# Order of paired waits, one matmul moved by one place, and identity products at three more places, in a fused scan and feed-forward kernel

**Profiler page.** The page is one execution under the profiler, slowest core; times in us unless marked ns, Lnnn a source line. Parts: engine busy times, 40 slices in busy tenths (PEclk is TensorE's granted clock), DMA queues, the critical chain, the costliest instruction groups (busy, mean ns, idle before and its releaser), DMA issues.

```text
span 1263.1 us, 28684 instructions
## 1 busy us (share of the span) xinstructions
PE 949.7 (75%) x7122; PEld 846.5 (67%) x7122; DVE 1204.3 (95%) x6183; ACT 861.4 (68%) x2792; POOL 1001.7 (79%) x2107
## 2 busy tenths in 40 slices
PE   5677777777777777777777777777777777777787
PEld 4576666666666666666666666666666666666687
DVE  5999999999999999999999999999999999999961
ACT  4676677777777777777777777777777777776642
POOL 3789888888888888888888888888888888877752
PEclk9999999999999999999999999999999999999999
DMA  2411111111111101111110111110111111011000
GB/s 66 152 34 30 33 35 35 20 21 37 33 35 37 24 22 32 35 34 37 36 22 19 37 33 36 36 28 19 30 34 35 36 37 20 19 34 32 5 10 7
DMA packets 163127, 41.55 MB, mean 33 GB/s; under 512 B 135313, under 2 KB 152977, under 8 KB 162961
## 3 DMA queue, kind: packets, MB, share of 16 engines
q1 hardware_dynamic: 162112, 39.64, 14.4%
q10 hardware_dynamic: 848, 0.07, 0.1%
HBM read 28.46 MB, written 9.11 MB: 30 GB/s over the span
## 4 chain that ended last, share of the span: by engine, by line
DVE 85%; issue 8%; PE 4%; ACT 1%; POOL 1%; DMA 0%; ACTq 0%; SPq 0%; POOLq 0%
DVE Pk L904 19%; DVE S L935 19%; DVE delta L910 16%; DVE PS L918 10%; DVE PS L926 8%; DVE cst L963 3%; DVE gate_t L980 2%; DVE shift L971 1%; DVE bo L955 1%; DVE cmv L967 1%; PE PS L1278 1%; DVE PS L948 1%; DVE xpT L990 1%; PE PS L1363 1%; PE PS L1311 1%
## 5 line engine op out<-in xcount | busy, mean ns | idle before, releaser
L466 POOL TENSOR_TENSOR bS<-S,vb_ring 128x96 f32<-128x96 f32 x1022 | 414.9, 406 | 198.3 <-DVE S L935 195.9
L630 ACT ACTIVATE PS<-PS 128x96 f32<-128x96 f32 (+1 forms) x1024 | 267.8, 262 | 302.8 <-PE PS L1267 169.3
L625 ACT ACTIVATE G<-S,r_ring 128x96 f32<-128x96 f32 (+1 forms) x1024 | 406.7, 397 | 42.1
L1267 PE MATMUL PS<-bS,ident 128*128 128x96 f32 x1024 | 222.1, 299 | 262.3 <-DVE PS L918 256.2
L1267 PEld LDWEIGHTS PS<-bS,ident 128*128 128x128 f32 x1024 | 153.1, 189 | 344.2 <-POOL bS L466 309.1
L457 POOL TENSOR_TENSOR Pq<-S,q_ring 128x256 f32<-128x256 f32 x512 | 376.4, 735 | 0.7 <-DVE S L935 0.7
L935 DVE SCALAR_TENSOR_TENSOR S<-PS,r_ring,G 128x96 f32<-128x96 f32 (+1 forms) x1024 | 350.3, 342 | 2.4 <-ACT PS L630 2.3
L1278 PE MATMUL PS<-Pq,ident 128*128 128x128 f32 x2048 | 280.3, 281 | 31.2 <-POOL Pq L457 31.2
L918 DVE TENSOR_TENSOR PS<-delta,PS 128x96 f32<-128x96 f32 (+1 forms) x1024 | 293.9, 287 | 1.3
L904 DVE TENSOR_TENSOR Pk<-S,PS 128x96 f32<-128x96 f32 (+1 forms) x1024 | 287.3, 281 | 2.8 <-POOL Pk L447 0.7
L910 DVE TENSOR_REDUCE delta<-Pk 128x3 f32<-128x99 f32 (+1 forms) x1024 | 288.1, 281 | 1.4
(11 more groups left out here) (118 smaller groups left out, 1179.3 us busy)
## 6 DMA issues: line engine op xcount, KB each, us to landing
q_ring<-q_scratch SPq DMA_DIRECT2D x32, 256.0 KB
kn_ring<-kn_scratch SPq DMA_DIRECT2D x32, 256.0 KB, 3.0
vb_scratch<-vb_st SPq DMA_DIRECT2D x32, 128.0 KB, 4.9
vb_ring<-vb_scratch SPq DMA_DIRECT2D x32, 128.0 KB, 2.1
bo_own<-bo SPq DMA_DIRECT2D x252, 8.0 KB, 1.9
x_in<-x_dram SPq DMA_DIRECT2D x32, 64.0 KB
kn_scratch<-kn_st SPq DMA_DIRECT2D x126, 16.0 KB
out_dram<-o_st SPq DMA_DIRECT2D x31, 64.0 KB
```

The costliest lines, as they stand in the source:

```text
L466: nc.gpsimd.tensor_tensor(bS[:, HALF[h]], S[:, (g - 1) % SR, HALF[h]], vb_ring[:, c % 2, 1, HALF[h], s].unsqueeze(2).to_broadcast([P, ROWS ...
L625: nc.scalar.activation(G[:, HALF[h]], S[:, (g - 1) % SR, HALF[h]], ACT.Copy, scale=r_ring[:, c % 2, 1, s:s + 1]).then_inc(G_ready[h], 1)
L630: nc.scalar.activation(U[h], pre[h], ACT.Tanh).then_inc(U_ready[h], 1)
L1267: nc.tensor.matmul(PS[:, A, 0:ROWS[0] * N], ident[:, :], bS[:, HALF[0]].rearrange("p i j -> p (i j)"), start=False, stop=True, skip_group_ ...
```

**Starting point.**

- time, median of 3 runs: 1265.05 us (1262.69 to 1265.13)
- the profiled execution's own time: 1264.94 us
- its span: 1263.1 us
- mean granted TensorE clock: 0.995
- VectorE busy: 1204.3 us (95%)
- GpSimd busy: 1001.7 us (79%)
- TensorE matmul busy: 949.7 us (75%)
- ScalarE busy: 861.4 us (68%)
- chain that ended last: DVE 85%, issue 8%, PE 4%

**Task.**

```python
def step(S, inp):                       # 512 steps, one after the other
    logits_t, k_t, v_t, beta_t, q_t = inp
    ...                                 # uw: softmax weights of the best 2 of 4 blocks
    kn = k_t / (norm(k_t) + 1e-6)
    delta = v_t - einsum('bnij,bnj->bni', S, kn)
    outer = delta[..., :, None] * kn[..., None, :]
    S_upd = tanh(beta_t[..., None] * S + outer)
    S_new = (1 - w) * S + w * S_upd
    Sq = einsum('bnij,bj->bni', S_new, q_t)
    block_out = Sq * (Sq * sigmoid(Sq))
    return S_new, einsum('bn,bnd->bd', sm, block_out)
...
h = silu(tlin(x, w1, s1)) * tlin(x, w2, s2)
h = gelu(tlin(h, h1, s)); h = gelu(tlin(h, h2, s)); out = tlin(h, w3, s3)
...
x = x + layernorm(attn(layernorm(x)))
x = x + layernorm(ffn(layernorm(x)))
```

**Modification.** The waits of several instructions change places; in the scan, TensorE's add waits for the outer product first and for the decayed state second. One of the 16 matmuls of the first hidden layer moves from place 10 to place 9. Identity products are added at place 0 of turns 1 and 2 and at place 9 of turns NC - 2 and NC - 1 (30 and 31).

```diff
-            def norm_apply(n, dst, src, ready, c):
+            def norm_apply(n, dst, src, ready, c, free=None, count=0):
                 act.wait_ge(shift_ready[n], c + 1)
+                if free is not None:
+                    act.wait_ge(free, count)
                 nc.scalar.activation(dst, src, ACT.Identity, bias=shift[:, n:n + 1], scale=crs[:, n:n + 1]
                                      ).then_inc(ready, 1)
...
-            def copy_x1nT(c):
+            def copy_x1nT(c, last=False):
                 act.wait_ge(x1nT_psum, c + 1)
+                if last:
+                    act.wait_ge(gate_psum, c)
+                    act.wait_ge(up_psum, c)
...
-            def gelu(dst, psum, ready, c):
+            def gelu(dst, psum, ready, c, used=None):
                 act.wait_ge(psum, c + 1)
+                if used is not None:
+                    act.wait_ge(used, c)
...
             def y_norm_last(c):
-                act.wait_ge(x1_ready, c)
-                norm_apply(NORM_Y, yn[:, :], tile_of(Y_BANK[c], 0), yn_ready, c)
+                norm_apply(NORM_Y, yn[:, :], tile_of(Y_BANK[c], 0), yn_ready, c, x1_ready, c)
...
             def gelu1_last(c):
-                act.wait_ge(h2_psum, c)
-                gelu(g1, h1_psum, g1_ready, c)
+                gelu(g1, h1_psum, g1_ready, c, h2_psum)
 
             def gelu2_last(c):
-                act.wait_ge(o_psum, c)
-                gelu(g2, h2_psum, g2_ready, c)
+                gelu(g2, h2_psum, g2_ready, c, o_psum)
 
             def o_norm_last(c):
-                act.wait_ge(o_staged, c)
                 if c < NC - 1:
-                    norm_apply(NORM_O, on[:, :], tile_of(DOWN_BANK[c], 0), on_ready, c)
+                    norm_apply(NORM_O, on[:, :], tile_of(DOWN_BANK[c], 0), on_ready, c, o_staged, c)
                 else:
                     act.wait_ge(shift_ready[NORM_IN], NC + 1)
+                    act.wait_ge(o_staged, c)
...
             def add_decayed(g):
 
+
+                pe.wait_ge(outer_ready[0], g + 1)
                 pe.wait_ge(bS_ready[0], g + 1)
-                pe.wait_ge(outer_ready[0], g + 1)
...
-            H1_AT = {6: (0, 3), 7: (3, 6), 8: (6, 11), 9: (11, 14), 10: (14, 16)}
+            H1_AT = {6: (0, 3), 7: (3, 6), 8: (6, 11), 9: (11, 15), 10: (15, 16)}
...
-            STAND_IN_AT = {-1: (15,), 0: range(CH), 1: range(6, 16), 2: range(6, 14), 3: (10,)}
+            STAND_IN_AT = {-1: (15,), 0: range(CH), 1: range(6, 16), 2: range(6, 14), 3: (10,), NC - 2: (9,), NC - 1: (9,)}
 
             def stand_in(n, k):
                 bank = F
                 if k == 3:
                     bank = SQ
                     pe.wait_ge(bo_ready, 2 * k)
+                elif k >= NC - 2:
+                    bank = Z
+                    pe.wait_ge(yn_ready, k - 1)
+                    pe.wait_ge(r_staged, NC)
                 for i in range(n):
-                    nc.tensor.matmul(tile_of(bank, i % MH), ident[:, :], ident[:, :], start=True, stop=True, skip_group_check=True)
+                    nc.tensor.matmul(tile_of(bank, 3 if k >= NC - 2 else i % MH), ident[:, :], ident[:, :], start=True, stop=True, skip_group_check=True)
...
+                if k in (1, 2) and p == 0:
+
+                    stand_in(6, 1)
                 if real(k - 1) and p in SUM_Q_AT:
                     sum_q(k - 1, *SUM_Q_AT[p])
...
             def hidden1_last(c, n0, n1):
-                hidden_last(h1, u, u_ready, h1_psum, c, n0, n1)
+                hidden_last(h1, u, (u_ready[1], u_ready[0]), h1_psum, c, n0, n1)
```

More of the change, by code:

```diff
@@ L762, in y_norm_last @@
             def y_norm_last(c):
-                act.wait_ge(x1_ready, c)
-                norm_apply(NORM_Y, yn[:, :], tile_of(Y_BANK[c], 0), yn_ready, c)
+                norm_apply(NORM_Y, yn[:, :], tile_of(Y_BANK[c], 0), yn_ready, c, x1_ready, c)
             def x1_norm_last(c):
-                act.wait_ge(x1nT_psum, c)
-                norm_apply(NORM_X1, x1n[:, :], x1[:, c % X1R], x1n_ready, c)
+                norm_apply(NORM_X1, x1n[:, :], x1[:, c % X1R], x1n_ready, c, x1nT_psum, c)
             def copy_x1nT_last(c):
-                act.wait_ge(gate_psum, c)
-                act.wait_ge(up_psum, c)
-                copy_x1nT(c)
+                copy_x1nT(c, True)
             def gelu1_last(c):
-                act.wait_ge(h2_psum, c)
-                gelu(g1, h1_psum, g1_ready, c)
+                gelu(g1, h1_psum, g1_ready, c, h2_psum)
             def gelu2_last(c):
-                act.wait_ge(o_psum, c)
-                gelu(g2, h2_psum, g2_ready, c)
+                gelu(g2, h2_psum, g2_ready, c, o_psum)
             def o_norm_last(c):
-                act.wait_ge(o_staged, c)
                 if c < NC - 1:
-                    norm_apply(NORM_O, on[:, :], tile_of(DOWN_BANK[c], 0), on_ready, c)
+                    norm_apply(NORM_O, on[:, :], tile_of(DOWN_BANK[c], 0), on_ready, c, o_staged, c)
                 else:
                     act.wait_ge(shift_ready[NORM_IN], NC + 1)
+                    act.wait_ge(o_staged, c)
                     nc.scalar.activation(on[:, :], tile_of(DOWN_BANK[c], 0), ACT.Identity, bias=shift[:, NORM_IN:NORM_IN + 1],
```

**Estimate beforehand.** VectorE was taken to set the scan's pace, about 2.32 us per step. 1265.05 - 1.7 (clock falls) + 0.1 (tail) gave some 1263.4, put at 1263.2 because falls cost slightly more than visible waits; range 1261.4 to 1265.0 us.

**After the run.** Change in run time: -0.26%.

The changed kernel took 1260.87 us (median of 13 runs, 1259.82 to 1261.98) against 1264.69 us (1261.94 to 1265.86) for the kernel before in runs beside it: ratio 0.9974, 95% interval 0.9966 to 0.9983, so 0.26% faster, 0.17% at the least; the two medians themselves are 3.8 us apart.

What follows compares the result with a forecast made beforehand.

Steps and rivals of the forecast that it cites:

- The likeliest outcome: Whole kernel: time within 0.2% of the kernel before, chance 0.58; faster by over 0.2% had 0.34, slower 0.08.
- The wait order of the scan's add: TensorE's add in the scan: swapping its two waits touches 0.11 us before the weight load, only adds slack; 0 for 512 steps.
- The moved matmul: First hidden layer, matmul moved to place 9: about 0.11 us out of the way of the down product.
- The clock in turn 30: Turn 30, near 1167 us: identity products at place 9 keep TensorE's clock up, returning VectorE's 1.25 us wait for the down product.
- The clock near the start: Turn 1, near 64 us: identity products at place 0 keep TensorE's clock up, returning VectorE's 0.47 us wait for the tanh.
- The tail: After the scan: y and x1 norms gain, last two gelus and output norm lose; 2 x 0.07 - 3 x 0.07, about +0.1 us.
- The way to slower: Scan's add: late wait as own instruction delays weight load 0.07 us, 0.04 covered; 15 us, 1280; chance of slower 0.08.

**Why the forecast had the sign and about half of the size.**

The forecast was 1263.2 us, 1.9 us off 1265.05; measured was a ratio of 0.9974, which is 3.3 us off (the medians of the 13 runs each are 3.8 us apart). The likeliest outcome was given as "within 0.2%", with 0.58, and the time moved 0.26%, which had been given 0.34. The forecast range was 1261.4 to 1265.0 us: 0.9974 of 1265.05 is 1261.8 and lies in it, the measured median itself, 1260.87 us, lies 0.5 us below it. The main causes of the gain are two of about equal size: 1.8 us from VectorE's statistics of the down product no longer waiting, 0.065 us in each of 28 turns, and some 1.3 us from TensorE's clock not falling to half in turn 30. (A turn is one chunk of 16 steps, at places 0 to 15.) The forecast had the second of them and not the first. Its other gain, 0.47 us near the start, did not show either, so the sign rests on the one term at turn 30, and the forecast fell short because of a term that it put at nothing.

**The wait order of the scan's add: the step that failed.** The forecast counted 0 for 512 steps, since the add's result, by way of the tanh, met a busy VectorE with about 0.04 us to spare. For that chain it was right: the weight load starts 0.05 us behind the outer product in place of 0.12 (medians), the tanh ends 0.13 us before the blend in place of 0.07, and the 15 other places keep their mean of 2.32 us. What it missed is that the add is the head of everything TensorE does in a step, and at place 10 something else hangs on that: the down product, which VectorE's statistics read at the start of the next step. They began 0.05 us late in each turn from 4 on, and the step that starts at place 10 took 2.404 us. With the wait order alone put into the kernel before, that step fell to 2.340 us, and the kernel took 1263.9 us against 1265.3. So the term that was put at 0 is 28 x 0.065 = 1.8 us.

**The moved matmul: the same step missed.** The forecast gave it only the place in turn 30, and 0.11 us there, which is the time of one instruction. A float32 matmul of the program appears as two, so the edit takes two out from in front of the down product, which then starts 0.51 us behind the add in place of 0.74, so 0.23 us earlier, and it does so in every turn from 4 on. Alone it too brought the step of place 10 to 2.338 us and the kernel to 1263.4 us against 1265.3. The two edits are each enough, and their gains do not add: the changed kernel, which has both, takes 2.339 us for that step. In turn 30 the moved matmul alone did not help: where the clock fell with it in place, the turn took 39.0 us in two traces, against 38.5 in the two without it.

**The clock in turn 30: mechanism and size right.** The forecast read 1.25 us of VectorE idle at turn 30 and took the fall for the cause. That step fell from 3.72 to 2.34 us, of which 0.065 is the point above, so 1.3 us. With all the new identity products taken out of the changed kernel turn 30 took 38.98 us again, and 37.08 with them; put alone into the kernel before they gave 37.20 and 1264.0 us against 1265.3. Without those at turns 30 and 31 the clock fell in turn 30 in four of five traces and stayed up in one, so what they are worth in a median is less than what they are worth in an execution with the fall: with only this later pair taken out the median rose from 0.9974 to 0.9978 of the kernel before, which the interval does not resolve, while the ten runs split into five of 1260.14 to 1260.94 us with a mean clock of 0.997 to 0.999 and five of 1262.09 to 1263.77 us with 0.993 to 0.995. Of the products at turn 30 and at turn 31, which matter was not tried.

**The clock near the start: not settled.** The forecast gave the identity products in turns 1 and 2 0.47 us. In the changed kernel the clock did not fall in turn 1 but at place 8 of turn 0, where it cost 0.42 us. With those products alone taken out, the clock fell in turn 1, turns 0 and 1 were 0.4 us longer without the first step, and the ratio was 0.9973 in place of 0.9974, no difference. Which place falls goes with the length of the first step, and that with the moment at which the clock first rises: 22.2 to 22.3 us into the span in the three traces with a fall in turn 0, 22.9 to 24.6 us in the other five. With the products of turns 1 and 2 or those of turns 30 and 31 out the loss was 0.0004 of the time at most, with both out 0.0018, on another chip, and the intervals reach 0.001 to either side. How the gain is shared between the two pairs stays open, and what the products of turns 1 and 2 are worth in the median lies below what these runs resolve. In the pair of traces compared, turns 0 and 1 gave 0.1 us without the first step, in place of the 0.47 that was forecast.

**The tail: right.** The forecast had 0.07 us gained at each of two norms and 0.07 lost at each of the last two gelus and the last norm, about +0.1 us in sum. The tail, from the start of the last add to the end, grew from 47.28 to 47.34 us. The four traces with the new order there have 47.33 to 47.35 us, the four with the old one 47.26 to 47.29, so the 0.06 us show in every trace. The y and x1 norms start 0.04 us behind their releaser in place of 0.10. The last chunk's gelus and last norm went the other way. ScalarE's timeline of the kernel before:

```profile
1250.29 1.09 ACT L752 ACTIVATE g<-PS 128x512 f32<-128x512 f32 x2 [4.26 <-PE PS L1491]
...
1255.71 0.60 ACT L752 ACTIVATE g<-PS 128x512 f32<-128x512 f32 x1 [4.33 <-PE PS L1519]
...
1259.56 0.46 ACT L789 ACTIVATE on<-PS,shift,crs 128x128 f32<-128x128 f32 x1 [0.76 <-POOL o_st L493]
```

And of the changed kernel:

```profile
1245.65 1.08 ACT L759 ACTIVATE g<-PS 128x512 f32<-128x512 f32 x2 [4.37 <-PE PS L1501]
...
1251.13 0.60 ACT L759 ACTIVATE g<-PS 128x512 f32<-128x512 f32 x1 [4.39 <-PE PS L1529]
...
1255.04 0.46 ACT L790 ACTIVATE on<-PS,shift,crs 128x128 f32<-128x128 f32 x1 [0.89 <-POOL o_st L493]
```

TensorE's products end at 1250.26 and 1255.68 before and at 1245.55 and 1251.03 after, GpSimd's sum at 1259.52 before and 1254.94 after. So the three gaps are 0.03 to 0.04 us before, and 0.10 each after, where the wait that ends last now stands second. In the scan's add and in the two norms the edit puts the later wait first, and for these three it is the other way round.

**The way to slower did not come.** The forecast feared that a late wait standing as an instruction of its own would delay the weight load by 0.07 us, and had the two orders the wrong way round. It is the wait written second that stands as an instruction of its own: in the kernel before that was the late one, which started 0.04 us behind the outer product's end and took 0.05 us before the weight load could follow. With the late wait written first the weight load waits for it itself and starts 0.06 us earlier.

**What to carry to other kernels.**

An engine that shows no idle time can still be held up by a few hundredths of a microsecond at one place of a repeated pattern; compare the lengths of the steps by place before calling a handover slack, and follow everything that stands behind the instruction that gets faster, not only its own reader. Where an instruction has two waits, write the one that ends last first, so that the early one stands in the instruction in front, and decide it pair by pair from the trace. Filler products against a fall of the clock belong where a fall is seen in several executions, and are to be judged by many runs with the granted clock of each, since a single trace shows one of several courses.

**What the runs showed of the hardware.**

The order of two waits is worth 0.06 us on TensorE (0.116 against 0.053 us from the end of the instruction that releases it to the weight load, medians over all steps) and as much on ScalarE (0.10 against 0.04 us). In all eight traces the wait that is written second stands as an EVENT_SEMAPHORE instruction in front (0.05 us long before the scan's add, 0.02 us before a norm on ScalarE), and the one written first is carried by the instruction itself. When the late one is in front, the add's weight load starts 0.04 + 0.05 + 0.03 us behind the releaser; when it is not, 0.05. Trainium skill, "Perfetto Trace Analysis", section "Identifying Dependency Chains", says that instructions which wait for several engines may have EventSemaphore instructions inserted in front of them for the additional conditions. The traces agree, with one in front of each of the 512 adds.

Before the last step the clock went between two levels, 1.00 and 0.50 of full speed (2.4 and 1.2 GHz). In turn 30 of the kernel before it fell after steps in which TensorE had idled for 0.74 and 1.22 us:

```profile
1162.04 0.43 PE L1267 MATMUL PS<-bS,ident 128*128 128x96 f32 x2 [0.74 <-DVE PS L918]
...
1164.39 0.49 PE L1267 MATMUL PS<-bS,ident 128*128 128x96 f32 x2 [1.22 <-DVE PS L918]
```

With eight more identity instructions in the second of those gaps it stayed up in all three traces that had them; with those four matmuls absent it fell in four traces and stayed up in one, after an idle time of 0.96 us. Such idle times alone do not say whether it falls: in turn 20 of the kernel before it fell after 0.99, 0.92 and 0.74 us, in the three turns before and after that one, with 0.99, 0.74 and 0.74 us at the same places, it did not. Trainium skill, "TensorE: Matmul & The Clock Gate", section "Part 1: The HAM clock gate (the "warmup" mystery)", says that the clock is set by how busy the engine has been recently, and that the number of slow matmuls at a kernel's start differs from run to run. The traces agree as far as one execution each of eight nearly equal kernels can: 33 to 44 matmul instructions had started before the clock first rose, 22.2 to 24.6 us into the span.
